# Two attention layers interleaved with their feed-forward steps: the side steps of a cycle gathered between its scores and its values

## The chip, the cores and the metric

One core of a Trainium2 chip. The metric is the device time of one execution in microseconds, as the median of several runs.

## What is computed

The reference runs four residual blocks over `x` (4 batches, 256 tokens, 128 channels), each on the layer-normalised state and with a gate in front:

```python
x = x + tanh(g_xattn[0]) * L0_xattn(layernorm(x), ctx)   # causal self attention + cross attention, 16 heads of 8
x = x + tanh(g_ffn[0])   * L0_ffn(layernorm(x))          # 8 experts, grouped top-2 routing, silu
x = x + tanh(g_xattn[1]) * L1_xattn(layernorm(x), ctx, ctx)  # cross attention only
x = x + tanh(g_ffn[1])   * L1_ffn(layernorm(x))          # 8 experts top-2 with gelu, and a shared expert
```

The context has 1601 rows of 64 channels per batch.

## The kernel before, in words

The attention is the main track. It is cut into 224 cycles. A cycle takes one tile of 128 keys and half of the heads (8 of 16) against all 256 queries, and a list `CYCLES` gives their order. The work of the four batches and two layers is laid out in eight phases; a phase is the attention of one batch in one layer. Layer 0 has 30 cycles per phase (4 of self attention, 26 of cross attention), layer 1 has 26. Phases 0, 1, 4 and 5 are layer 0; phases 2, 3, 6 and 7 are layer 1.

A cycle k has two units. At the even unit 2k TensorE makes the scores of cycle k (`score_cycle`, line 1302), and ScalarE the wide exponential over three banks (`exps`, line 753). At the odd unit 2k+1 TensorE multiplies the probabilities of the cycle before with the values (`value_cycle(k - 1)`, line 1335), and ScalarE makes the narrow exponential over the fourth bank. The scores of a cycle wait only for the wide exponential of the one before; the values wait for both.

Everything else is a side step: the preparation of the next phase's attention (context transpose `ctxT`, `keys`, `values`, `q_cross`, `qk_self`, the `bound` and `count` of the softmax shift), and the feed-forward work of the phase before (`xT_ffn`, `router0`, and per expert `gate`, `up`, `expert`; in layer 1 `hidden`, `gelu`, `gateT`, `gated`, `expert1`). The lists `FIRST_REST`, `SECOND`, `MIDDLE`, `RESTART` and `FINISH` give their order. `side_slots` spreads a phase's list evenly over the phase's units, so a step stands behind an even or an odd unit. Every engine walks the same order through `phase_slots` and does its own part of each step. No engine reorders.

Side steps use two banks of PSUM in turn, `spare[0]` and `spare[1]`. `spare_take` makes TensorE wait until the step two before has been read out of its bank. VectorE or ScalarE read a bank out and free it. A `gate` goes through three engines: TensorE's product, ScalarE's tanh (line 820), VectorE's product (line 1222, which frees the bank). An `up` is read by VectorE (line 1228), which leaves the hidden values that `expert` multiplies with its second weights. The `key_split` steps are reductions and casts of VectorE over 1601 columns (lines 928 to 940).

At some odd units VectorE has an `output`: when the last value cycle of a head group is done, it transposes `acc` (line 1016), divides, and adds into `y`. The first value cycle of the next group waits for that transpose.

Of the kernel before, what the change touches and what calls it, by code (L numbers as in the profile page):

```python
# [198 lines left out]
def side_steps(F):  # L199
    if F in (PROLOGUE, 0):  # L200
        return SECOND if F == 0 else FIRST + FIRST_REST
    if F >= PHASES - 1:
        return FINISH if F < EPILOGUE else AT_END
    return MIDDLE if layer_of(F - 1) == 0 else RESTART


def side_slots(F):

    n = UNITS_OF[F]
    slots = [[] for _ in range(n)]  # L210
    first, steps = 0, side_steps(F)
    if F == 0:
        first = SELF_UNITS - 1
        for i, step in enumerate(FIRST_REST):
            slots[i * first // len(FIRST_REST)].append((PROLOGUE, step))
    places = sum(kind not in UNPLACED for kind, _ in steps)
    room = n - first - (TAIL if F < PHASES - 1 else 0)
    at = 0
    for step in steps:
        slots[first + min(at, places - 1) * room // places].append((F, step))  # L220
        at += step[0] not in UNPLACED
    return slots


# [32 lines left out]
def flamingo(nc, x, ctx_512, g_xattn, g_ffn, Wk, bk, Wq, bq, Wv, bv, Wck, bck, Wcq, bcq, Wcv, bcv, Wp, bp,  # L257
             gate_w, w13, w2, W1q, b1q, W1k, b1k, W1v, b1v, W1o, b1o,
             gate1, Wf1, bf1, Wf2, bf2, Ws1, bs1, Ws2, bs2, route_scale, out):
    with ExitStack() as ctx:  # L260
# [460 lines left out]
        def phase_slots():  # L721

            for step in FIRST:
                yield None, PROLOGUE, step
            for F in range(PHASES):
                for n, steps in enumerate(side_slots(F)):
                    yield FIRST_UNIT[F] + n, F, None
                    for counted, step in steps:
                        yield None, counted, step

            for u in range(2 * len(CYCLES), 2 * len(CYCLES) + 2 * LAG):
                yield u, EPILOGUE, None
            for step in side_steps(EPILOGUE):
                yield None, EPILOGUE, step
# [844 lines left out]
```

## Time and profile before

| | us |
|---|---|
| median of 3 runs | 700.17 (699.22 to 702.66) |
| profiled execution | 702.53 |
| its span, first to last instruction | 700.7 |
| TensorE's matmuls, busy | 564.9 |
| ScalarE, busy | 505.4 |
| VectorE, busy | 337.3 |
| mean granted clock of TensorE | 0.936 |

PE is TensorE, PEld its weight loads, ACT ScalarE, DVE VectorE. A matmul's end is modelled, so starts are better read than ends: the distance from the start of one block of matmuls to the start of the next says how long it holds the engine.

### The profile page before, as it was taken

The page shows a single profiled execution, that of the slowest core. Times are in us where ns is not written, and L with a number is a line of the kernel's source. Part 1 is how long each engine was busy: PE and PEld are TensorE (multiplying, and loading weights), DVE is VectorE, ACT ScalarE, POOL GpSimd, SP SyncE. Part 2 cuts the span into 40 slices and gives each one's busy share as a digit, 9 for nine tenths or more (in the row PEclk, how much of TensorE's full clock was granted, in tenths as well). Part 3 has the DMA queues.
Part 4 walks back from the last instruction along what each step waited for, and adds up shares of the span by engine and source line. Part 5 has one row for each costly group of instructions (what it writes and reads, how often), then busy time and mean ns, then how long its engine had stood idle before and what let it go on. Part 6 is the DMA issues. An engine that isn't in the chain of part 4 may idle for free. (4 is left out here: it accounts for less than half of the span.)

```text
span 700.7 us, 24052 instructions
## 1 busy us (share of the span) xinstructions
PE 564.9 (81%) x10635; PEld 319.6 (46%) x10635; DVE 337.3 (48%) x1034; ACT 505.4 (72%) x613; POOL 11.5 (2%) x32
## 2 busy tenths in 40 slices
PE   3669895889979898798677877888987989878756
PEld 2447552455534454344343444455543555334334
DVE  6551461466514865346615473158641675213243
ACT  2348796876789568888756987776687855999842
POOL 3000000000000000000000000000000000000000
PEclk9589998999999999899989999999999999999886
DMA  5374114002220041120400204000400004100000
GB/s 170 94 248 124 48 58 147 2 2 79 67 65 3 2 144 35 25 84 2 144 22 7 79 3 146 11 3 2 143 32 5 2 3 143 34 2 2 2 10 8
DMA packets 30204, 38.61 MB, mean 55 GB/s; under 512 B 10408, under 2 KB 26374, under 8 KB 30086
## 3 DMA queue, kind: packets, MB, share of 16 engines
q1 hardware_dynamic: 29510, 35.30, 15.4%
q8 instruction: 94, 1.54, 1.0%
q0 software_dynamic: 576, 1.57, 0.7%
q14 instruction: 24, 0.20, 0.1%
HBM read 6.77 MB, written 0.52 MB: 10 GB/s over the span
## 5 line engine op out<-in xcount | busy, mean ns | idle before, releaser
L753 ACT ACTIVATE probs<-score_ps 128x1536 f32<-128x1536 f32 (+1 forms) x448 | 432.0, 1010 | 119.7 <-PE score_ps L1302 101.9
L1335 PE MATMUL acc<-probs,vo 128*9 128x256 f32 (+1 forms) x3328 | 228.9, 392 | 21.7 <-issue 13.9
L1302 PE MATMUL score_ps<-qo,ko 32*128 32x256 f32 (+1 forms) x1664 | 108.3, 335 | 49.0 <-ACT probs L753 40.8
L1335 PEld LDWEIGHTS acc<-probs,vo 128*9 128x9 f32 (+1 forms) x3328 | 81.6, 92 | 100.8 <-issue 26.8
L1302 PEld LDWEIGHTS score_ps<-qo,ko 32*128 32x128 f32 (+1 forms) x1664 | 64.0, 186 | 124.6 <-ACT probs L753 88.7
L1390 PE MATMUL spare<-xT,w13T 128*32 128x256 f32 x1024 | 68.0, 383 | 10.6 <-DVE hidT L1222 5.5
L1016 DVE STREAM_TRANSPOSE turned<-acc 128x512 f32<-128x512 f32 x24 | 17.2, 716 | 102.0 <-PE acc L1335 97.4
L1390 PEld LDWEIGHTS spare<-xT,w13T 128*32 128x32 f32 x1024 | 29.1, 110 | 37.1 <-DVE hidT L1222 13.1
L1390 PE MATMUL spare<-w2T,hidT 128*32 128x128 f32 x1024 | 34.2, 274 | 3.6 <-DVE hidT L1228 3.6
L820 ACT ACTIVATE qp_self<-spare 128x512 f32<-128x512 f32 x32 | 19.0, 595 | 21.2 <-PE spare L1390 20.7
L1222 DVE SCALAR_TENSOR_TENSOR hidT<-qp_self,spare 128x512 f32<-128x512 f32 x32 | 22.0, 687 | 23.5 <-ACT qp_self L820 22.4
L1390 PEld LDWEIGHTS spare<-w2T,hidT 128*32 128x32 f32 x1024 | 27.7, 110 | 10.3 <-DVE hidT L1228 5.9
L1390 PE MATMUL spare<-w_cv,cxT 128*32 128x128 f32 (+1 forms) x816 | 31.0, 291 | 1.6 <-ACT vo L803 1.6
L1228 DVE SCALAR_TENSOR_TENSOR hidT<-hidT,spare 128x512 f32<-128x512 f32 x32 | 22.0, 688 | 20.7 <-PE spare L1390 20.0
L1390 PEld LDWEIGHTS spare<-w_cv,cxT 128*32 128x32 f32 (+1 forms) x816 | 24.8, 117 | 7.2 <-ACT vo L803 1.8
L793 ACT ACTIVATE kf<-spare,qk_b 128x512 f32<-128x512 f32 (+1 forms) x32 | 18.7, 601 | 8.3 <-PE spare L1477 8.2
L1477 PE MATMUL spare<-cxT,w_ck 128*128 128x512 f32 (+1 forms) x64 | 20.7, 424 | 2.6 <-DVE w_ck L1129 2.0
L1170 DVE TENSOR_TENSOR cxT<-spare,cxT 64x512 fp32r<-64x512 f32 (+2 forms) x20 | 9.8, 488 | 25.6 <-ACT cxT L783 25.0
L1390 PE MATMUL spare<-ident,xn 128*32 128x128 f32 x256 | 11.9, 311 | 12.3 <-DVE xn L898 10.4
L803 ACT ACTIVATE vo<-spare 128x512 f32<-128x512 f32 (+1 forms) x32 | 16.6, 519 | 4.1 <-PE spare L1390 3.9
L1100 DVE SCALAR_TENSOR_TENSOR y<-spare,combine,y 128x128 f32<-128x128 f32 x56 | 17.0, 345 | 4.9 <-PE spare L1390 4.8
L1390 PE MATMUL spare<-ident,raw 128*32 128x128 f32 x384 | 15.0, 298 | 2.7 <-issue 2.0
(191 smaller groups left out, 526.1 us busy)
## 6 DMA issues: line engine op xcount, KB each, us to landing
ko<-kp_cross SPq DMA_DIRECT2D x26, 800.5 KB, 5.8
raw<-in_L_ffn_w_weight SPq DMA_DIRECT2D x12, 256.0 KB, 3.1
qo<-qp_cross SPq DMA_DIRECT2D x24, 128.0 KB, 2.1
cx<-in_ctx SPq DMA_DIRECT2D x4, 384.0 KB
qo_self<-qp_self SPq DMA_DIRECT2D x12, 128.0 KB, 2.3
ko_self<-kp_self POOLq DMA_DIRECT2D x12, 128.0 KB, 2.8
qo<-zeros SPq DMA_DIRECT2D x8, 128.0 KB, 3.3
xs<-in_x SPq DMA_DIRECT2D x4, 128.0 KB, 2.6
```

What stands on the lines that cost most here:

```text
L753: act.activation(dst, src, ACT.Exp, scale=SCALE).then_inc(probs_ready, 1)
L793: spare_free(act.activation(kf[:, c0:c1], ps[:, 0:c1 - c0], ACT.Identity, bias=qk_b[:, bias:bias + 1]), use)
L803: spare_free(act.activation(v_cross[lane][0:rows, k0:k0 + n, :, 0:D], ps[0:rows, 0:n * C].rearrange("p (t h d) -> p t h d", t=n, h=H), ACT ...
L820: act.activation(gate_tanh, ps[:], ACT.Tanh, scale=0.5).then_inc(tanh_ready, 1)
L1016: dve.transpose(turned[:].rearrange("p n b w -> p (n b w)"), acc[:]).then_inc(acc_read, 1)
L1100: ins = dve.scalar_tensor_tensor(ffn[lane][:, t, :], src, combine[:, t, e:e + 1], ffn[lane][:, t, :], ALU.mult, ALU.add)
L1222: spare_free(dve.scalar_tensor_tensor(hidT[:, i % 2, :, :].rearrange("p c t -> p (c t)"), gate_tanh, 1.0, ps[:], ALU.add, ALU.mult), use)
L1228: spare_free(dve.scalar_tensor_tensor(hid, hid, 0.5, ps[:], ALU.mult, ALU.mult), use)
L1302: mm = pe.matmul(score_ps[0:keys, at:at + nq], k_op[rows, PAIR * g + n, kt * P:kt * P + keys], q_op[rows, PAIR * g + n, q0:T], start=(n == ...
L1335: mm = pe.matmul(acc[32 * i:32 * i + D + 1, T * n + q0:T * n + T], v_op[0:keys, kt, h, :], probs[0:keys, k % PROBS, at:at + nq], start=(kt ...
L1390: mm = pe.matmul(out[c:d], w[:, c:d], x, start=start, stop=stop, skip_group_check=True)
L1477: mm = pe.matmul(ps[:, 0:c1 - c0], ck_w[layer_of(F + 1)][:, n, :], cxT[lane][:, c0:c1], start=(n == 0), stop=(n == 1))
```

## The change

Three lines at the end of `side_slots`. The steps of every odd unit are appended to those of the even unit before it. The odd unit keeps its value cycle, its narrow exponential and its output, and has no steps. So in every cycle all side steps stand between the scores and the values on TensorE, between the wide and the narrow exponential on ScalarE, and ahead of an output on VectorE. The order among the side steps stays.

```diff
     for step in steps:
         slots[first + min(at, places - 1) * room // places].append((F, step))
         at += step[0] not in UNPLACED
+    for i in range(0, n, 2):
+        slots[i] += slots[i + 1]
+        slots[i + 1] = []
     return slots
```

Some places that the prediction speaks of, even place | odd place:

```
phases 1, 5:  ln_attn2 | xT_attn      q_cross | values3
              expert2 | up3           key_split2 gate4 expert3 | up4
              up7 | expert7
phases 2, 6:  expert2 | up3           key_split2 gate4 expert3 | up4
              up1 | key_split0 gate2  expert1 up2 | key_split1 gate3
              up5 | gate6 expert5     up6 | gate7      expert6 | up7 expert7
              ln_attn2 xT_attn | q_cross       bound | count
phase 3:      ln_attn0 | ctxT0        gated1 | expert1 0
phase 4:      ln_attn0 | ctxT0        hidden0 at an odd place
              count | gated1          expert1 0 | (none)
phase 0:      xT_attn | qk_self       (none) | shift
```

## Rows read from the trace of the kernel before

**Rows 1.** The page's first part: busy us, share of the span, instructions.

```profile
PE 564.9 (81%) x10635; PEld 319.6 (46%) x10635; DVE 337.3 (48%) x1034; ACT 505.4 (72%) x613; POOL 11.5 (2%) x32
```

**Rows 2.** Groups by line: busy us, mean ns, idle before and its releasers.

```profile
L753 ACT ACTIVATE probs<-score_ps 128x1536 f32<-128x1536 f32 (+1 forms) x448 | 432.0, 1010 | 119.7 <-PE score_ps L1302 101.9 <-PE score_ps L1312 10.5
L1335 PE MATMUL acc<-probs,vo 128*9 128x256 f32 (+1 forms) x3328 | 228.9, 392 | 21.7 <-issue 13.9 <-ACT probs L753 5.2 <-DVE turned L1016 1.5
L1302 PE MATMUL score_ps<-qo,ko 32*128 32x256 f32 (+1 forms) x1664 | 108.3, 335 | 49.0 <-ACT probs L753 40.8 <-issue 6.0 <-DMA ko<-kp_cross 1.5
```

**Rows 3.** Stretch of phase 1's experts: us; PE, PEld, DVE, ACT, POOL busy; clock, DMA.

```profile
147.00:185.00 38.00, 34.97 (x736) 20.73 (x728) 26.85 (x66) 23.34 (x29) 0.00 (x0) 1.00 0.19 68
```

**Rows 4.** Time line, phase 1, three engines: start, us, line, tiles, [idle, releaser].

```profile
162.35 1.07 PE L1390 MATMUL spare<-xT,w13T 128*32 128x256 f32 x16 [0.66 <-DVE hidT L1222]
...
164.67 1.06 PE L1390 MATMUL spare<-w2T,hidT 128*32 128x128 f32 x32
...
165.25 0.59 ACT L820 ACTIVATE qp_self<-spare 128x512 f32<-128x512 f32 x1
...
165.55 1.05 PE L1335 MATMUL acc<-probs,vo 128*9 128x256 f32 x16
...
165.98 0.69 DVE L1222 SCALAR_TENSOR_TENSOR hidT<-qp_self,spare 128x512 f32<-128x512 f32 x1 [0.79 <-ACT qp_self L820]
...
166.72 0.59 PEld L1390 LDWEIGHTS spare<-xT,w13T 128*32 128x32 f32 x16 [0.63 <-DVE hidT L1222]
...
169.05 1.05 PE L1335 MATMUL acc<-probs,vo 128*9 128x256 f32 x16
...
169.91 1.06 PE L1390 MATMUL spare<-w2T,hidT 128*32 128x128 f32 x32
```

**Rows 5.** Time line: four other side steps that waited, and one release.

```profile
182.66 0.69 DVE L1228 SCALAR_TENSOR_TENSOR hidT<-hidT,spare 128x512 f32<-128x512 f32 x1
183.41 1.08 PE L1390 MATMUL spare<-w2T,hidT 128*32 128x128 f32 x32 [0.66 <-DVE hidT L1228]
...
237.47 1.07 PE L1390 MATMUL spare<-xT,w13T 128*32 128x256 f32 x16 [0.71 <-DVE hidT L1222]
...
256.53 1.07 PE L1390 MATMUL spare<-xT,w13T 128*32 128x256 f32 x16 [0.27 <-DVE hidT L1222]
...
431.10 1.08 PE L1390 MATMUL spare<-wf,hidT 128*32 128x128 f32 x32 [0.62 <-DVE hidT L1263]
```

**Rows 6.** Time line, phase 2, from the transposed input to the count.

```profile
270.42 0.43 DVE L1156 COPY xT<-spare 128x256 f32<-128x256 f32 x1 [0.83 <-PE spare L1390]
...
270.96 0.61 PE L1390 MATMUL spare<-xT,w_q 128*32 128x256 f32 x8
...
274.15 0.28 PE L1496 MATMUL spare<-q_sign,bounds 128*48 128x256 f32 x1
...
275.56 0.18 PE L1500 MATMUL spare<-ones,safe 16*1 16x1 f32 x2 [0.15 <-DVE safe L968]
```

**Rows 7.** Time line of VectorE at the start of phase 3.

```profile
287.85 0.72 DVE L1016 STREAM_TRANSPOSE turned<-acc 128x512 f32<-128x512 f32 x1 [8.29 <-PE acc L1335]
...
289.96 0.68 DVE L1170 TENSOR_TENSOR cxT<-spare,cxT 64x512 fp32r<-64x512 f32 x1 [0.78 <-ACT cxT L783]
```

**Rows 8.** List of waits: us in total, times, the longest.

```profile
PE spare L1390 <- DVE hidT L1222: 5.5, 12, 0.7
...
PE spare L1390 <- DVE hidT L1228: 3.6, 6, 0.9
...
PE score_ps L1302 <- DMA ko<-kp_cross: 1.5, 1, 1.5
```

**Rows 9.** Stretch at the end of phase 1, with the granted clock behind POOL.

```profile
200.00:209.00 9.00, 6.91 (x88) 2.60 (x88) 0.00 (x0) 6.77 (x7) 0.00 (x0) 0.81 0.27 66
```

**Rows 10.** Time line of TensorE: two blocks that waited, in phases 1 and 3.

```profile
201.49 1.60 PE L1335 MATMUL acc<-probs,vo 128*9 128x256 f32 x16 [1.58 <-ACT probs L753]
...
331.68 1.08 PE L1390 MATMUL spare<-w_cv,cxT 128*32 128x128 f32 x32 [1.62 <-ACT vo L803]
```

## The prediction

> **What bounds the kernel now.** The views were read in this order: busy shares, groups by line, stretches, time line, list of waits. No engine is full over the span: TensorE 564.9 us of 700.7, ScalarE less [rows 1]. The groups by line show how they take turns: the exponentials of ScalarE waited 101.9 us for scores, and the scores waited 40.8 us for exponentials [rows 2]. So some stretches go by ScalarE and others by TensorE. In a cycle without side steps the wide exponential, its signal and the next scores make the loop, and TensorE has time to spare in it. Where two side steps stand in a cycle TensorE sets the pace. In the longest such stretch, the experts of layer 0, it is busy 34.97 of 38.00 us at full clock [rows 3]. There are four of these stretches, and this is where the prediction is decided.
>
> The time line of that stretch shows how long one block holds the queue, from its start to the start of the next: an expert step 164.67 to 165.55, 0.88 us; a value cycle 169.05 to 169.91, 0.86 us [rows 4]. I use 0.87 us for a value cycle. TensorE takes its instructions in order, so a side step whose operand isn't there stops everything behind it. What was queued ahead of it is its cover.
>
> **The change part by part.** Nothing is added or removed; 176 steps (138 of them with TensorE work) in 150 of 224 cycles move from behind the value cycle to ahead of it. The number of instructions between two score cycles stays the same. By busy time alone the change is worth nothing; it can only move waits. For a pair of steps A (even place) and B (odd place) the order goes from S, A, V, B, S' to S, A, B, V, S'. The cover between A and B shrinks by V (0.87 us), that between B and the next A' grows by V. So a B that waits today, or would wait if it came 0.87 us sooner, costs up to 0.87 us; an A' that waits today can get as much back, but only where its operand stems from the B that came sooner.
>
> *Experts, layer 0 (four phases).* (1) In the third cycle of up, gate, expert (expert 2, then up 3) the up step waits for the bank of gate 3, which VectorE frees after a long key reduction: it starts at 162.35, 0.66 us late, with V already done [rows 4]. VectorE's date doesn't move, so V comes after it: 0.87 us, four times, 3.5 us. (2) One cycle on, gate 4, expert 3 and then up 4: the tanh of gate 4 starts at 165.25, when the wide exponential lets ScalarE go; VectorE frees the bank from 165.98 to 166.67, and up 4 goes at 166.72. Without V it would stand there from 165.55, 1.17 us [rows 4]. V moves behind it: 0.87 us, four times, 3.5 us. (3) Up 7, then expert 7: expert 7 already waits 0.66 us with V ahead [rows 5]. In the two 60-unit phases V goes behind it, 0.87 us each, 1.7 us; in the two others both are in the odd place already, 0. (4) Up 5, gate 6, expert 5 in the 52-unit phases: expert 5 loses cover, but VectorE then does the output later, and up 6 gets its 0.27 us back: 0. (5) Steps that gain: up 2 waits 0.71 us in the 52-unit phases [rows 5], at an A place after a gate in a B place. That gate now waits for the combine weights of expert 0 instead, so I give these back only against the other small losses there. Sum 8.7 us. Bounds: 0 if VectorE and ScalarE come as much sooner as the steps do (they can't in (1) and (2), which hang on a reduction and an exponential), and 12 if every wait is lost whole (0.66 + 0.87 in ten places, less what is paid now).
>
> *Other pairs in which B reads A.* The transposed input, then the query projection in the two 52-unit phases: the copy of VectorE starts at 270.42 and takes 0.43, the projection goes at 270.96 with V between [rows 6]. Without V it waits about 0.7 us: 1.4 us. The same pair in phase 0 (key and query projections): 0.8 us. Bound, then count, same phases: bound ends at 274.43, VectorE's three instructions let count go at 275.56, and V was in between [rows 6]. The next scores stood right behind count; now V does, so they go a value cycle and the change to another kind of matmul later, 1.0 us: 2.0 us. Gated 1, then the first expert of layer 1 in phase 3: 0.87 lost; the same pair in phase 4 crosses a cycle and gets back its wait of 0.62 us [rows 5]: 0.3 net. Sum 4.5 us; bounds 2 and 6.
>
> *VectorE's own order.* The output of a head group (transpose of `acc`, 0.72 us, and two or three more) stands between the steps of the even and of the odd place. Steps of the odd place now come ahead of it. At the start of phases 3 and 4 that is the low half of the context: in phase 3 the transpose went at 287.85, the two subtractions, which wait for ScalarE, from 289.96 [rows 7]; phase 4 has the same order. Now the transpose waits behind them, about 3 us later, and with it the value cycle that starts the next group and all scores behind it. Some of that is taken up by the wait for the normalised input that follows. I take 2.5 us for both, bounds 1.0 (0.5 each, if the layer norm absorbs it) and 3.6 (if TensorE's clock falls there). A second such place in phase 4 is in that bound.
>
> *Rest.* Hidden 0 of phase 4 loses its cover for the copy of the input (0.45); a narrow exponential behind the Gelu and its table (0.5); phase 0's branch, now ahead of V, whose V runs at the lower clock (0.4); hidden 0 of phase 3 gains 0.15: 1.2 us. The moved steps issue no DMA themselves. SP and POOL walk their own lists, whose order stays; they wait for VectorE's splits, which come at most a cycle sooner or a microsecond later, and are hidden by the cycles up to the next phase: scores waited for placed keys once, 1.5 us, at the start [rows 8]. Without that cover such a wait would cost those 1.5 us per phase. Weight turns and values at odd places: their banks were freed two steps before, so V wasn't needed: 0. Keys at odd places go by ScalarE, whose sum per cycle is unchanged: 0.
>
> *Sum.* 8.7 + 4.5 + 2.5 + 1.2 = 16.9 us. The profiled execution took 702.53 us (its span 700.7 and 1.8 around it), so it would take 719.4. That is 2.4 above the median of the runs shown, 700.17; on the median the sum gives 717.1. I say 717.0, and 711 to 722 for this case by the bounds above. A change of under 0.5%, 3.5 us, can't be told from none.
>
> **The rivals.** *The clock falls too.* Some of the waits grow: expert 7 would stand 1.8 us in phases 1 and 5 (the output now stands ahead of its operand on VectorE), gate 2 about 1.65 us in phases 2 and 6. For: at 201.49 a value cycle that had waited 1.58 us took 1.60 us instead of the usual 1.05, and the granted clock of the stretch around it was 0.81. Against: the block at 331.68 waited 1.62 us and ran at full speed, 1.08 [rows 9, 10]. That stretch lost (1 - 0.81) x 9 = 1.7 us of full speed; with four places, 7 us, so 724. It decides from waits of about 1.6 us in these places. The Trainium skill ("TensorE: Matmul & The Clock Gate", Part 1) says that the half rate is the default and only activity lifts it; by that rule alone every long wait would count, and the time would be that of this rival.
>
> *Hidden after all.* ScalarE or VectorE, not TensorE, ends last in most of these cycles, or their results come as much sooner as the steps are issued. Then only (1) and the context order remain, in part: 700 to 705. For it speaks the 40.8 us in which scores waited for exponentials [rows 2]; against it, that the expert stretches have hardly any such wait, and that a later score moves the exponential too.
>
> *Faster.* The longer cover V + S ahead of every A step pays: the waits of side steps for `hidT` are 5.5 us in 12 places and 3.6 in 6 [rows 8], and about half are at A places; with expert 1's wait about 4.8 us come back. For that to decide, B's operands must mostly be early: V's absence costs under 2.5 us. Then about 697. Up 3, up 4 and expert 7 speak against it.
>
> **How the numbers follow.** Lost cover at full clock, 717: 0.60. The clock too, 724: 0.20. Hidden, 700 to 705: 0.13. Faster, 697: 0.07. The range 705 to 727 takes in the first two with their bounds and leaves out 0.20. Faster by over 0.5% (under 696.7): 0.06 of the last case; within 0.5%: its other 0.01 and 0.09 of the hidden one, up to 703.7; slower: 0.04 of that one and the first two, 0.84.
>
> **What would show it.** In the profile after: in the expert stretches, up 3 and up 4 start at the same distance from VectorE's release as now, with the value cycle behind them, and the cycle is 0.87 us longer; waits of TensorE's side steps for `hidT` grow by 8 to 9 us; count waits for `safe` by 1 us twice; the waits of value cycles for `turned` (VectorE's output) appear at the start of phases 3 and 4; busy times stay. Wrong if these steps wait no longer than now, if the granted clock of the expert stretches falls from 1.00, or if wide exponentials wait for scores no longer than today's 101.9 us.

## The result, and the profile after

| | before | after |
|---|---|---|
| median, us | 700.17 (699.22 to 702.66) | 718.55 (715.01 to 719.38) |
| ratio | | 1.0243 (1.0219 to 1.0267) |
| profiled execution, us | 702.53 | 719.38 |
| mean granted clock | 0.936 | 0.926 |

The change makes the kernel 2.4% slower, 17.0 us by the ratio (15.3 to 18.7), 16.85 between the two profiled executions. Every ratio here is one of fast executions; a single execution, of experiment 6, was in the slow state: it is left out of the ratio, and the trace of that kernel is from it. First the page of the changed kernel: its busy times, and the groups that answer to [rows 1, 2].

```profile
PE 572.9 (80%) x10635; PEld 316.8 (44%) x10635; DVE 337.5 (47%) x1034; ACT 506.1 (71%) x613; POOL 11.5 (2%) x32
...
L756 ACT ACTIVATE probs<-score_ps 128x1536 f32<-128x1536 f32 (+1 forms) x448 | 434.0, 1010 | 152.6 <-PE score_ps L1305 130.8
L1338 PE MATMUL acc<-probs,vo 128*9 128x256 f32 (+1 forms) x3328 | 234.5, 398 | 28.3 <-ACT probs L756 14.2
...
L1305 PE MATMUL score_ps<-qo,ko 32*128 32x256 f32 (+1 forms) x1664 | 110.1, 339 | 27.8 <-ACT probs L756 26.8
```

The same instructions run; ScalarE now waits 130.8 us for scores instead of 101.9, and scores wait 26.8 us for exponentials instead of 40.8: the scores have become the later of the two. TensorE's busy time rose by 8.0 us, which the prediction had excluded; 7.4 of it is in the value and score groups (5.6 and 1.8), whose means rose from 392 and 335 ns to 398 and 339. That goes with a lower granted clock outside the expert stretches (0.926 against 0.936 over the span). The stretch that answers to [rows 3] stayed at full clock:

```profile
147.00:185.00 38.00, 32.94 (x683) 19.05 (x672) 26.17 (x64) 23.91 (x30) 0.00 (x0) 1.00 0.19 67
```

The best ruler turned out to be the length of a cycle: from the start of one cycle's score block in the time line to the start of the next. 132 of 223 such lengths agree in the two traces within 0.03 us, so the differences stand out one by one. The time line of phase 1 shows the three that the prediction leaned on, beside [rows 4, 5]:

```profile
162.62 1.07 PE L1393 MATMUL spare<-xT,w13T 128*32 128x256 f32 x16 [1.52 <-DVE hidT L1225]
163.51 1.05 PE L1338 MATMUL acc<-probs,vo 128*9 128x256 f32 x16
...
166.38 0.59 ACT L823 ACTIVATE qp_self<-spare 128x512 f32<-128x512 f32 x1
...
167.11 0.69 DVE L1225 SCALAR_TENSOR_TENSOR hidT<-qp_self,spare 128x512 f32<-128x512 f32 x1 [1.65 <-ACT qp_self L823]
...
167.85 1.07 PE L1393 MATMUL spare<-xT,w13T 128*32 128x256 f32 x16 [0.99 <-DVE hidT L1225]
168.74 1.05 PE L1338 MATMUL acc<-probs,vo 128*9 128x256 f32 x16
...
185.39 1.08 PE L1393 MATMUL spare<-w2T,hidT 128*32 128x128 f32 x32 [1.52 <-DVE hidT L1231]
```

Up 3 (162.62) waits 1.52 us where it waited 0.66, up 4 (167.85) 0.99, and expert 7 (185.39) 1.52 instead of 0.66; the value cycle stands behind each of the first two. Their cycles are 0.85, 0.87 and 0.85 us longer. The list of waits:

```profile
PE spare L1393 <- DVE hidT L1225: 11.7, 10, 1.5
...
PE spare L1393 <- DVE hidT L1231: 4.6, 4, 1.5
...
PE acc L1338 <- DVE turned L1019: 4.3, 2, 2.2
```

The waits for `hidT` grew by 6.2 and 1.0 us [rows 8], a little less than the 8 to 9 foreseen, and value cycles now wait for VectorE's output, twice. Phase 2, where [rows 6] had the projection and the count:

```profile
276.27 0.64 PE L1393 MATMUL spare<-xT,w_q 128*32 128x256 f32 x8 [0.62 <-DVE xT L1159]
...
281.75 0.18 PE L1503 MATMUL spare<-ones,safe 16*1 16x1 f32 x2 [1.13 <-DVE safe L971]
281.87 1.05 PE L1338 MATMUL acc<-probs,vo 128*9 128x256 f32 x16
```

The projection waits 0.62 us (it didn't), the count 1.13 instead of 0.15. At the start of phase 3 [rows 7], VectorE and TensorE:

```profile
296.72 1.41 DVE L1173 TENSOR_TENSOR cxT<-spare,cxT 64x512 fp32r<-64x512 f32 x2 [10.87 <-ACT cxT L786]
298.16 0.72 DVE L1019 STREAM_TRANSPOSE turned<-acc 128x512 f32<-128x512 f32 x1
...
299.13 1.05 PE L1338 MATMUL acc<-probs,vo 128*9 128x256 f32 x16 [2.13 <-DVE turned L1019]
...
302.98 1.08 PE L1393 MATMUL spare<-ident,xn 128*32 128x128 f32 x16 [2.22 <-DVE xn L901]
```

The subtractions now stand ahead of the transpose, and the value cycle behind it waits 2.13 us.

### The profile page after: what moved, and what is told of

It reads as the page before. It is cut to its first block and busy times, and to the rows that moved or that the text cites. A ratio compares the mean times of both kernels' runs of the same rounds, so it can differ in the third digit from the quotient of the medians.

```text
span 717.4 us, 24050 instructions
## 1 busy us (share of the span) xinstructions
PE 572.9 (80%) x10635; PEld 316.8 (44%) x10635; DVE 337.5 (47%) x1034; ACT 506.1 (71%) x613; POOL 11.5 (2%) x32
## 5 line engine op out<-in xcount | busy, mean ns | idle before, releaser
L756 ACT ACTIVATE probs<-score_ps 128x1536 f32<-128x1536 f32 (+1 forms) x448 | 434.0, 1010 | 152.6 <-PE score_ps L1305 130.8
L1338 PE MATMUL acc<-probs,vo 128*9 128x256 f32 (+1 forms) x3328 | 234.5, 398 | 28.3 <-ACT probs L756 14.2
L1338 PEld LDWEIGHTS acc<-probs,vo 128*9 128x9 f32 (+1 forms) x3328 | 86.6, 93 | 106.0 <-issue 32.6
L1305 PE MATMUL score_ps<-qo,ko 32*128 32x256 f32 (+1 forms) x1664 | 110.1, 339 | 27.8 <-ACT probs L756 26.8
L1393 PE MATMUL spare<-xT,w13T 128*32 128x256 f32 x1024 | 65.7, 383 | 15.4 <-DVE hidT L1225 11.7
L1393 PEld LDWEIGHTS spare<-w_cv,cxT 128*32 128x32 f32 (+1 forms) x816 | 22.8, 115 | 6.6 <-ACT vo L806 1.8
L1393 PE MATMUL spare<-ident,xn 128*32 128x128 f32 x256 | 12.5, 323 | 11.8 <-DVE xn L901 10.3
L1338 PE MATMUL acc<-probs,vo_self 128*9 128x256 f32 (+1 forms) x256 | 16.7, 370 | 6.1 <-issue 2.6
```

The source lines that it names most:

```text
L756: act.activation(dst, src, ACT.Exp, scale=SCALE).then_inc(probs_ready, 1)
L1305: mm = pe.matmul(score_ps[0:keys, at:at + nq], k_op[rows, PAIR * g + n, kt * P:kt * P + keys], q_op[rows, PAIR * g + n, q0:T], start=(n == ...
L1338: mm = pe.matmul(acc[32 * i:32 * i + D + 1, T * n + q0:T * n + T], v_op[0:keys, kt, h, :], probs[0:keys, k % PROBS, at:at + nq], start=(kt ...
L1393: mm = pe.matmul(out[c:d], w[:, c:d], x, start=start, stop=stop, skip_group_check=True)
```

## Experiments

Diffs are against the changed kernel in experiments 1 to 5, 7 and 8, and against the kernel before in 6 and 9 (11 is 9 with the change, 12 stands on 9). Differences in us are worked out from the ratio to the kernel before, measured beside each variant; cycle differences come from the time lines.

**1. Only the expert stretches.** The merge is done where a cycle holds a gate, up or expert.

```diff
     for i in range(0, n, 2):
+        if any(kind in ("gate", "up", "expert") for _, (kind, _) in slots[i] + slots[i + 1]):
             slots[i] += slots[i + 1]
             slots[i + 1] = []
```

> Steps are gathered only in cycles that hold a gate, an up or an expert of layer 0 (phases 1, 2, 5, 6); all others stay as before. Lost cover in these stretches: 8.7 us by the prediction's terms, so 709 against 700.2 before, about half of the whole change's 18.4. If the clock sets the cost (it stayed at 1.00 in these stretches after the change): nearly all of the loss is elsewhere and this kernel stays within 3 us of before. If every gathered cycle costs something: 46 of the 122 gathered pairs with steps on both sides, so 7 us, spread evenly over the stretch and not on up 3, up 4 and expert 7.

Measured 708.49, ratio 1.0092 (1.0068 to 1.0116), plus 6.4 us. The expert cycles sum to 7.9 us in the time line: about 2.5 each in phases 1, 2 and 5 and 0.6 in phase 6. The ten cycles of up 3, up 4 and, in phases 1 and 5, expert 7 are 0.84 to 0.87 longer each. The 2.5 of phase 2 hold 1.4 at up 7 and expert 7, which had no price: a stall put down to issue stands there inside expert 6's block (1.04 us in this kernel and in the changed one). The stretch of phase 1 ran at a clock of 1.00 here too, so neither of the other two theories holds.

**2. Only up 3 and up 4.** Eight cycles of 224.

```diff
     for i in range(0, n, 2):
+        if any(step in (("up", 3), ("up", 4)) for _, step in slots[i + 1]):
...
```

> Only eight cycles of 224 are gathered: expert 2 with up 3, and gate 4, expert 3 with up 4, in four phases. Lost cover: one value cycle each, 8 x 0.87 = 7.0 us, so 707, and no other cycle changes by more than 0.1 us. If VectorE and ScalarE come sooner as the steps do: under 2 us. If the cost is spread over all gathered cycles: 8 of 122 pairs, about 1 us.

Measured 708.12, ratio 1.0098 (1.0062 to 1.0134), plus 6.9 us. The eight cycles grew by 0.85 to 0.87 each, 6.9 us together. So 8 of the 122 gathered pairs carry some 40% of the change's loss. The claim that no other cycle moves missed: cycles of phases 0, 3, 4 and 7 moved both ways. In phase 7, where nothing was gathered, value cycles ran at the lower clock, as this one of the time line did:

```profile
648.29 1.90 PE L1339 MATMUL acc<-probs,vo 128*9 128x256 f32 x16
```

**3. Everything but the priced pairs.**

```diff
+    priced = (("up", 3), ("up", 4), ("expert", 7), ("q_cross", 0), ("qk_self", 0), ("count", 0), ("expert1", 0),
+              ("ctxT", 0), ("hidden", 0), ("shift", 0))
     for i in range(0, n, 2):
+        if F == PHASES - 1 or not any(step in priced for _, step in slots[i + 1]):
...
```

> Everything is gathered but the pairs that the prediction gave a price (up 3, up 4, expert 7, the projections behind the transposed input, count, expert 1 behind gated 1, the low half of the context, hidden 0, the branch of phase 0). Lost cover: within 2 us of before, small losses at the starts of the phases against gains at gate 2 to up 2 of phases 2 and 6. If the cost is spread over all gathered cycles: 95 of 122 pairs, plus 14 us. If the clock is what costs (the trace after shows value cycles of 1.90 us at the Gelu of phase 3 and in phase 7, which are gathered here too): plus 4 to 6 us.

Measured 700.35, ratio 0.9981 (0.9956 to 1.0006): no change that the interval shows. In sum, gathering these pairs costs nothing. Two gains stood out: 0.62 us where the first values come sooner (phases 1 and 5), and 0.62 net at up 1, gate 2, up 2 (phases 2 and 6).

**4. The mirror image**, all steps behind the values.

```diff
     for i in range(0, n, 2):
-        slots[i] += slots[i + 1]
-        slots[i + 1] = []
+        slots[i + 1] = slots[i] + slots[i + 1]
+        slots[i] = []
```

> The mirror image: the even unit's steps are moved behind the value cycle to the odd unit's, so the order is S, V, A, B, S'. Here too no value cycle stands between A and B. Lost cover as the prediction has it (what counts is where a waiting B stands against VectorE's date): up 3 and up 4 come no sooner than before and cost nothing; expert 7, the projection behind the transposed input and count lose their value cycle, 1.7 + 2.2 + 2.0, and steps that wait at an A place (gate 2 to up 2) get one more: 703 to 706. If any gathering of A and B costs one value cycle per chained pair: 715 to 718, as after. If ScalarE is what decides (its side steps now behind the narrow exponential): over 710.

Measured 708.86, ratio 1.0101 (1.0069 to 1.0133), plus 7.1 us: above the forecast of 703 to 706, below the rivals. The price of up 3 was expected to vanish, but was 0.86 again. The time line says why:

```profile
159.46 1.81 DVE L933 TENSOR_REDUCE k_range<-kf 128x1 f32<-128x1601 f32 x1
...
162.64 0.69 DVE L1225 SCALAR_TENSOR_TENSOR hidT<-qp_self,spare 128x512 f32<-128x512 f32 x1 [0.21 <-DVE bounds L923]
...
163.38 1.07 PE L1393 MATMUL spare<-xT,w13T 128*32 128x256 f32 x16 [1.54 <-DVE hidT L1225]
```

VectorE's date isn't fixed. The reduction follows the product of up 2, and up 2 stands at an even place; moved behind the value cycle, it takes the reduction, the seven small instructions for the key bounds behind it, and the release of the bank with it: the product that frees the bank starts 3.16 us after the cycle's scores (162.64 against 159.48). In the kernel before it was 2.30:

```profile
159.31 0.51 PE L1302 MATMUL score_ps<-qo,ko 32*128 32x256 f32 x8
...
161.61 0.69 DVE L1222 SCALAR_TENSOR_TENSOR hidT<-qp_self,spare 128x512 f32<-128x512 f32 x1 [0.21 <-DVE bounds L920]
```

In the change itself, which leaves even places where they were, the date stays, at 2.29.

**5. Only the other priced pairs.**

```diff
+    priced = (("q_cross", 0), ("qk_self", 0), ("count", 0), ("expert1", 0), ("ctxT", 0), ("hidden", 0), ("shift", 0))
     for i in range(0, n, 2):
+        if F < PHASES - 1 and any(step in priced for _, step in slots[i + 1]):
...
```

> Gathered are only the priced pairs outside the expert stretches: the projections behind the transposed input, count, expert 1 of layer 1 behind gated 1, the low half of the context, hidden 0 of phase 4, the branch of phase 0. Lost cover and VectorE's order, by the prediction's terms: 4.5 + 2.5 + 1.2 = 8.2 us, so 709. Hidden: under 3 us. If the clock decides outside the expert stretches: over 11 us.

Measured 713.72, ratio 1.0169 (1.0115 to 1.0224), plus 11.9 us: more than the 8.2 expected, which lie at the lower edge of the interval (8.1 to 15.7). The surplus is at the low half of the context: 2.3 us in phase 3, 3.7 in phase 4, where the full change paid 0.8 and 1.6. In phase 3 the time line shows why:

```profile
294.10 0.72 DVE L1021 STREAM_TRANSPOSE turned<-acc 128x512 f32<-128x512 f32 x1
...
295.08 1.90 PE L1340 MATMUL acc<-probs,vo 128*9 128x256 f32 x16 [2.81 <-ACT probs L758]
...
296.74 1.30 PE L1395 MATMUL spare<-ident,cx 128*32 128x128 f32 x20
```

The value cycle goes 0.26 us after the end of VectorE's transpose and 3.32 us after its cycle's scores, just as in the changed kernel (0.25 and 3.31), so the same wait for `turned` holds it. (The row names ScalarE, whose last exponential ended between the two; the one that this value cycle reads was done about 2 us sooner.) The difference is what stands behind it. Here the next block of the context (296.74) follows the value cycle, and its 1.2 us are paid; in the changed kernel it is gathered ahead of the value cycle and runs inside the wait. The value cycle also ran at the lower clock here, 1.90 against 1.05. In phase 4, gathering the cycles that follow gives 1.3 us back. Experiments 1, 3 and 5 together are 6.4 - 1.3 + 11.9 = 17.0 us, the ratio's 17.0 for the whole change. That is closer than the three intervals warrant, and experiments 1 and 3 both count a few expert cycles worth -1.4.

**6 and 7. VectorE's key reductions away from the experts**, ungathered and gathered (the four `key_split` steps follow expert 7).

```diff
-        if e < SPLITS:
-            steps.append(("key_split", e))
...
+          + LN_ATTN[0:1] + KEY_SPLIT[0:1] + VALUES[1:2] + LN_ATTN[1:2] + KEY_SPLIT[1:2] + VALUES[2:3] + LN_ATTN[2:]
+          + [("xT_attn", 0), ("q_cross", 0)] + KEY_SPLIT[2:3] + VALUES[3:] + KEY_SPLIT[3:] + WAIT
```

> The order of the kernel before, but the four key reductions and casts of VectorE stand behind expert 7 instead of between the experts (phases 1, 2, 5, 6). If VectorE's key reduction sets the date at which gate 3's bank comes free: up 3 waits no longer (0.66 us in each of four phases), and the waits behind the first reduction go too; about 5 us less than before, 693 to 698. If the date hangs on ScalarE's tanh: no change.

> The same with the change. Lost cover: without the reduction the bank of gate 3 is free in time, so the cycle of expert 2 and up 3 costs at most 0.3 us more than in the kernel with late splits and ungathered steps (0.86 us in the change itself), while gate 4, expert 3, up 4 still costs some 0.5 to 0.87, as it hangs on the tanh behind the wide exponential: 13 to 16 us above that kernel, 707 to 712. If gathering a pair costs a value cycle whatever VectorE does: 18 us above it, with 0.86 in the cycle of up 3.

As whole kernels both lose: 738.03 (1.0498, 1.0440 to 1.0555) and 747.84 (1.0666, 1.0633 to 1.0699). But as a test of the mechanism the pair is clear. In the gathered one:

```profile
161.48 1.05 PE L1392 MATMUL spare<-xT,w13T 128*32 128x256 f32 x16
...
166.66 1.07 PE L1392 MATMUL spare<-xT,w13T 128*32 128x256 f32 x16 [0.96 <-DVE hidT L1224]
...
195.37 1.08 PE L1392 MATMUL spare<-ident,xn 128*32 128x128 f32 x16 [4.18 <-DVE xn L900]
```

Up 3 (161.48) waits for nothing although it is gathered; its cycle takes 3.17 us in both, against 4.04 before and 4.89 after. Up 4 (166.66), which hangs on ScalarE's tanh, still pays 0.85, though VectorE's `key_split2` is gone from its cycle too. So it is VectorE's key steps that price the first, not the gathering. The kernels lose where the reductions now stand between the steps of the layer norm: the transposed input waits 4.18 us (195.37), and all waits for `xn` in the gathered kernel sum to 27.3 us, against 10.3 in the changed one. The rest of their loss wasn't broken down. The gathered kernel is 1.7 points above the other, 11.8 us and not the 13 to 16 expected.

**8. Output first.** The changed kernel, with VectorE alone put back at the start of phases 3 and 4.

```diff
+                if name == ("ctxT", 0) and F in (3, 4):
+                    held.append((F, name))
...
                         groups = OUTPUT_AT[u] + 1
+                    while held:
+                        side(*held.pop(0), groups)
```

> The changed kernel, but at the start of phases 3 and 4 VectorE does the output of the head group ahead of the low half of the context, as before the change; TensorE's and ScalarE's order stays as changed. VectorE's order as the cause: value cycles no longer wait there for the turned accumulator, 2.5 us less than the changed kernel (bounds 1.0 to 3.6), 715 to 717.5. If the loss there comes from the context's product standing ahead of the values on TensorE: same as the changed kernel, 718.5.

Measured 714.23, ratio 1.0202 (1.0159 to 1.0245), 2.9 us less than the changed kernel, though the two intervals overlap. Phase 3 in its time line:

```profile
297.03 1.05 PE L1343 MATMUL acc<-probs,vo 128*9 128x256 f32 x16 [0.35 <-ACT probs L756]
...
302.08 1.08 PE L1398 MATMUL spare<-ident,xn 128*32 128x128 f32 x16 [3.30 <-DVE xn L901]
```

The wait for `turned` is gone, but the next one, for the normalised input, is 3.30 instead of 2.22: three cycles together are only 0.2 us shorter. In phase 4 the same edit gave 3.6 back, more than the 1.6 lost there: 1.9 in the cycle that had waited 2.20 us for `turned`, and 1.7 in the next two, which ran at a granted clock of 0.56 and 0.75 in the changed kernel and at 1.00 here. So VectorE's order is the cause of the wait in phase 4; in phase 3 the layer norm would have held TensorE up anyway.

**9 to 11. Later key bounds, and up 7 ahead of expert 6.** The key bounds (seven small instructions behind the second reduction) go ahead of gate 6's product, and up 7 goes ahead of expert 6; ungathered, with four cycles gathered, and with the whole change.

```diff
-        steps.append(("expert", e))
-        if e + 1 < E:
-            steps.append(("up", e + 1))
-        if e < SPLITS:
+        pair = [("expert", e)] + [("up", e + 1)] * (e + 1 < E)
+        steps += pair[::-1] if e == E - 2 else pair
+        if e <= SPLITS:
             steps.append(("key_split", e))
...
-                    key_bounds(CROSS)
+                    if F not in (1, 2, 5, 6):
+                        key_bounds(CROSS)
+                elif i == SPLITS:
+                    key_bounds(CROSS)
```

> The order of the kernel before, ungathered, with two steps of the waiting chain taken apart in phases 1, 2, 5, 6: VectorE's eight small key-bound instructions leave gate 3's place and stand ahead of gate 6's product (only the 1.81 us reduction stays there), and up 7 changes places with expert 6, so that expert 7 has a whole expert step more between it and up 7. If the dates of VectorE are what TensorE waits for: up 3's cycle falls from 4.04 to 3.17 us and expert 7's from 4.05 to about 3.3, four times each, and up 2's of phases 2 and 6 by 0.6: 6 to 8 us under before, 692 to 695. If the waits only move on to up 6 and expert 6: same as before.

> The same, with four cycles gathered where the trace of the changed kernel has a net gain: values 0 of phases 1 and 5 (0.62 each), up 1 with gate 2 of phases 2 and 6 (0.23 lost there, 0.85 back in the next cycle): another 1 to 2.5 us, 690 to 694. If those gains hang on what was gathered around them: same as without.

> The late bounds and the swapped up 7 with the whole change. Lost cover: up 3 has nothing to wait for, so its cycle is 3.2 us gathered or not; expert 7 loses nothing in phases 1 and 5 and 0.7 to 0.9 in phases 2 and 6, where up 7, expert 6 and expert 7 now stand together; up 4 still costs 0.86. The change costs 13 to 15 us on this kernel, against 18.4 on the one before. If each gathered pair costs a value cycle by itself: 18 us again.

Ungathered: 694.35, ratio 0.9898 (0.9872 to 0.9925), 1% faster than before. From its time line:

```profile
159.45 0.69 DVE L1224 SCALAR_TENSOR_TENSOR hidT<-qp_self,spare 128x512 f32<-128x512 f32 x1
...
160.68 1.05 PE L1392 MATMUL spare<-xT,w13T 128*32 128x256 f32 x16
...
181.09 1.08 PE L1392 MATMUL spare<-w2T,hidT 128*32 128x128 f32 x32
```

Gate 3's product comes at 159.45, so up 3 (160.68) doesn't wait: four cycles of 3.17 instead of 4.04. No wait is listed at expert 7 (181.09); its cycle is 0.6 shorter in phases 1 and 5. In phases 2 and 6 the gain there (1.1 and 1.6) was mostly paid one cycle earlier (0.9 each). Up 2 gained nothing, against the forecast. With four more cycles gathered: 695.05 (ratio 0.9921, 0.9898 to 0.9944), no further gain. The 0.62 of the first values came, but the router took 0.25 of it back; the 0.87 that up 2's cycle won in phase 6 was paid by 0.87 in gate 2's, and in phase 2 gate 2's cycle lost more than that. With the whole change: 708.2 (ratio 1.0115, 1.0084 to 1.0146), 2.2 points or 15 us above the ungathered one, less than the 17.0 on the kernel before. Expert 7, with one more step between it and up 7, lost nothing by the gathering in phases 1 and 5 (3.4 us ungathered, 3.2 gathered). Up 3's cycle is 3.57 there, between the two forecasts: the reduction alone still ends late for it.

```profile
158.14 1.07 PE L1395 MATMUL spare<-xT,w13T 128*32 128x256 f32 x16 [0.20 <-DVE hidT L1227]
```

**12. Up 1 ahead of expert 0**, on top of 9, with the first values gathered in phases 1 and 5.

```diff
+        pair = [("softmax", 2)] * (e == 0) + [("expert", e)]
+        up = [("up", e + 1)] * (e + 1 < E)
+        steps += up + pair if e in (0, E - 2) else pair + up
```

> The kernel with late bounds, ungathered but for values 0 of phases 1 and 5, and with up 1 ahead of expert 0: expert 0's bank is read by VectorE only when the combine weights are there, so the step that needs that bank next (gate 2 before, 1.33 us late in phases 1 and 5 and 0.91 in 2 and 6) becomes expert 1, a step later. If that date is what TensorE waits for: 0.87 us back per phase, 3.5 us, and about 0.7 for the two gathered cycles, so 689 to 692. If expert 1 waits as long as gate 2 did: as with late bounds, 694.

Measured 694.58, ratio 0.9911 (0.9890 to 0.9933): no better than experiment 9. The wait moved on by one step:

```profile
153.84 1.08 PE L1395 MATMUL spare<-w2T,hidT 128*32 128x128 f32 x32 [0.19 <-DVE y L1103]
...
156.38 1.07 PE L1395 MATMUL spare<-xT,w13T 128*32 128x256 f32 x16 [1.02 <-DVE hidT L1227]
```

Gate 2's cycle, in which expert 1 (153.84) now waits 0.19, is 1.00 us shorter and the next, of up 2 (156.38), 1.04 longer, in phases 1 and 5. Counted from the scores of up 1's cycle, gate 2's product starts at 8.14 us, against 8.00 in experiment 9: VectorE's date behind its first reduction hardly moved.

## Why the prediction held, and where it missed

Predicted 717.0, measured 718.55: the direction, the size and the main mechanism were right, and several of the smaller terms were not. The terms, each in us of cycle length between the two profiled executions:

| step | predicted | measured |
|---|---|---|
| (1) expert 2, up 3, four phases | 3.5 | 3.4 |
| (2) gate 4, expert 3, up 4, four phases | 3.5 | 3.5 |
| (3) up 7, expert 7, phases 1 and 5 | 1.7 | 1.7 |
| (5) up 2 against gate 2, phases 2 and 6 | 0 | -1.2 |
| transposed input, query projection | 1.4 | 1.3 |
| bound, count | 2.0 | 2.0 |
| transposed input, phase 0 | 0.8 | -1.1 |
| gated 1, expert 1 | 0.3 | -0.5 |
| VectorE's output behind the context | 2.5 | 2.4 |
| branch of phase 0 | 0.4 | 1.6 |

Terms (1) to (3) are confirmed to a tenth by the time lines and by experiments 1, 2 and 7; in phase 5, 0.24 of term (3) lies one cycle ahead of expert 7's. The terms not listed, 0.8 together, came to about 0.2: hidden 0 cost 0.6 in phase 4 and gained nothing in phase 3, and behind the Gelu of phase 4 one cycle grew by 0.56 and the next shrank by 0.90. The listed rows and these sum to 13.3 us, so some 3.5 of the measured 16.85 lie at places without a term. That the sum agrees with the profiled pair so closely (16.9 against 16.85) is luck, since misses of both signs cancel, as below. The bounds as stated add up to some 4 to 23 us, 704 to 723, a wider range than the 711 to 722 given for this case.

- *Gains given back.* The 0.85 us that up 2 gained was not lost at gate 2, whose cycle grew by 0.23. The prediction netted the two to nothing.
- *The branch of phase 0.* Only the lower clock was charged to the value cycle behind it. The time line has it at 1.90 us behind a stall:

```profile
115.04 1.90 PE L1338 MATMUL acc<-probs,vo 128*9 128x256 f32 x16 [7.06 <-issue]
```

  From the start of that cycle's scores to the first instruction behind the branch it was 7.53 us before and 7.57 after. This is the pattern of up 3 again: a date that doesn't move, and a value cycle that now stands behind it, at the low clock. All five kernels with this cycle gathered ahead of the values (the changed one, experiments 5, 7, 8 and 11) have it at 9.4 us. The Trainium skill ("Runtime: NRT & Kernel Launch", "🔬 Instruction fetch mechanics") says that a taken branch outside the pages at hand forces a fetch before execution goes on; the wait, put down to issue and to no engine, agrees with that. No run here tells a fetch from the load of the flag that the branch reads.
- *Phase 0's projections.* The wait foreseen came (0.61 us), but in the profile before this cycle ran at the lower clock and after it didn't. Its length was anything from 4.3 to 6.7 us over the variants, so this term can't be told from chance.
- *VectorE's order.* The 2.4 us hide two cases: 0.8 in phase 3, which the layer norm would have taken anyway (experiment 8), and 1.6 in phase 4. The latter are 3.0 lost in two cycles, 0.8 of it by the clock, less 1.4 gained in a third, where the last step of the layer norm now stands ahead of an output. The prediction had counted this second place among its bounds of the loss. In experiment 3, which gathers it and leaves the low half of the context alone, that third cycle is 2.4 us shorter, the clock included. So it was luck in part that the term came out.
- *Expert 1.* Phase 3 lost the 0.87 foreseen (0.86). In phase 4 the profiled pair shows a gain of 1.37 where 0.62 was foreseen: the wait is gone, and the value cycle behind it holds TensorE 0.99 us instead of 1.69. Why it took 1.69 before wasn't isolated.
- *Not foreseen.* The stall behind phase 3's branch was 2.6 us shorter in the profile after; over all variants its cycle took 6.2 to 10.0. Value cycles at the low clock added 1.4 us at the Gelu of phase 3 and 2.0 in phase 7. The stall inside expert 6's block in phase 2 added 1.4 to a cycle priced at nothing; experiment 3, where that cycle is not gathered, has it too (1.76 us), so its cause stays open.

The rivals. *The clock falls too*: not where it was placed. The expert stretches kept 1.00, and expert 7 with its wait of 1.52 us ran at full speed (1.08). But it was right in part in another place: in phase 4 the cycle after the wait for `turned` took 3.29 us instead of 2.51, and all four kernels with that wait (the changed one, experiments 5, 7 and 11) have it at 3.0 to 3.3, all others at 2.5. The clock cost some 3.4 us more in phases 3 and 7 of that one execution. Phase 7 showed the same value cycles in experiment 2, where no step of that phase had moved, so those 2.0 us need no gathering; for phase 3 this stays open. The trace disagrees with the rule drawn from the Trainium skill ("TensorE: Matmul & The Clock Gate", Part 1) in the form of that rival, that every long wait would count. *Hidden after all*: refuted by experiment 2; eight cycles alone cost 6.9 us. *Faster*: right that some even places gain, but experiment 3 puts all of these gains at 1.3 us, with none inside its interval.

## What to carry to other kernels

In an in-order queue a block of work that waits for nothing is cover; price a reordering by asking, for each step that waits, whether the date it waits for moves with it. Where the date hangs on another engine's chain (a reduction, a tanh behind an exponential, a branch), a block that changes from ahead of the wait to behind it cost its whole length here; where nothing waited, gathering cost nothing that experiment 3 could show. The same rule works the other way: in experiment 5 a block left behind a long wait was paid in full, and in the changed kernel it ran inside the wait. To gain, shorten the chain that sets the date, as the late key bounds did, and check what the date behind it is: two edits here (up 1 with gate 2, up 1 ahead of expert 0) only passed the wait on, and one moved it to the layer norm.

## What the runs showed of the hardware

Where nothing is moved, cycle lengths mostly repeat within 0.03 us from one kernel's trace to the next (181 of 223 between the kernel before and experiment 2), but a few places don't: the stall behind phase 3's branch (cycles of 6.2 to 10.0 us), and value cycles at the lower clock, 1.90 us instead of 1.05, which come and go in phases 3 and 7. These rows of the changed kernel are such places:

```profile
342.02 1.90 PE L1338 MATMUL acc<-probs,vo 128*9 128x256 f32 x16 [1.09 <-ACT probs L756]
...
631.62 1.89 PE L1338 MATMUL acc<-probs,vo 128*9 128x256 f32 x16
```

Waits of 1.5 us ahead of up 3 and expert 7 were followed by blocks at full clock, while no wait is listed at 631.62: in these rows the length of the last wait alone doesn't tell which level a block gets.
